# A fused eight-layer block: the residual of its 4-bit layers on TensorE and ScalarE, and other times for the uses of a shared PSUM bank

### What is the reference?

```python
x = x + causal_attention(layernorm(x))        # 16 heads of 8
x = x + ffn(layernorm(x))                     # sqrt((x cos(theta))^2 + (x sin(phi))^2)
x = x + rope_attention(layernorm(x))          # 16 heads of 8, not causal
x = x + ffn(layernorm(x))
x = x + linear_attention_and_mlp(layernorm(x))
x = x + fp4_mlp(layernorm(x))
x = x + query_softmax_attention(layernorm(x))
x = x + fp4_mlp(layernorm(x))

def fp4_quant_dequant(x):                     # blocks of 16 along the features
    scale = maximum(max(abs(xb)) / 6, 1e-12)
    return nearest_of(0, .5, 1, 1.5, 2, 3, 4, 6)(xb / scale) * scale
def fp4_mlp(x):                               # 128 -> 352 -> 128
    h = silu(q(x) @ q(w_gate).T) * (q(x) @ q(w_up).T)
    return q(h) @ q(w_down).T
```

### Which lines change?

In the 4-bit layers TensorE starts each output tile with a product of the identity and the old x, and ScalarE copies the sum back to x; the addition on VectorE is gone. The statistics of the norm move to both sides of the reduction, and the first half's silu moves ahead of the normalisation. In the stream k, v and the feed-forward products get other times, `m_xn` gets a tile of its own, and up to 5 items share a group of square roots instead of 4.

```diff
--- before.py
+++ after.py
@@ -83,7 +83,7 @@
 SHIFT_ROWS = 2
 SHIFT_AT = 96
 LAG = 2
-ROOTS = 4
+ROOTS = 5
 
 
 def root_group(n, items):
@@ -140,7 +140,8 @@
         at(t0 + (0.82 if n else 3.30), "turn", n, 0, 4)
         at(t0 + 0.88, "xT", n)
         at(t0 + 1.06, "q", n)
-        at(t0 + 1.32, "k", n)
+        k_at = 1.68 if n else 1.32
+        at(t0 + k_at, "k", n)
         if n == 0:
             at(t0 + 0.93, "clear", n, 0, 0)
             at(t0 + 1.50, "bias", n)
@@ -149,11 +150,11 @@
             at(t0 + 3.60, "signs", n)
         if n == seqs:
             at(t0 - 6.40, "bias", n)
-        for a in range(2):
+        for a, first in enumerate((1.06, k_at)):
             for i in range(4):
-                at(t0 + 1.17 + 0.44 * a + 0.11 * i, "split", n, a, i)
+                at(t0 + first + (0.11 if n or a == 0 else 0.29) + 0.11 * i, "split", n, a, i)
         at(t0 + 2.20, "half", n, 0, 0)
-        at(t0 + 3.12, "v", n)
+        at(t0 + (3.68 if n else 3.12), "v", n)
         at(t0 + 3.15, "half", n, 0, 1)
         for q in range(QUADS):
             g = QUADS * n + q
@@ -177,14 +178,15 @@
         for t in range(4):
             at(r + 0.68 + 0.06 * t, "mnorm", n, 0, t)
         at(r + 1.10, "mT", n)
-        at(r + 1.34, "mpart", n, 0, 0)
-        at(r + 1.64, "mpart", n, 0, 1)
-        at(r + 1.95, "mtotal", n)
+        parts = (1.84, 3.10) if n < 2 * seqs - 1 else (1.34, 1.64)
+        for half in range(2):
+            at(r + parts[half], "mpart", n, 0, half)
+        at(r + parts[1] + 0.31, "mtotal", n)
         lo, hi = root_group(n, 2 * seqs)
         if n == hi:
-            at(r + 2.25, "mroot", n)
+            at(r + parts[1] + 0.61, "mroot", n)
             for i in range(hi - lo + 1):
-                at(r + 2.65 + 0.4 * i, "madd", lo + i)
+                at(r + parts[1] + 1.01 + 0.4 * i, "madd", lo + i)
     for i in range(late_loads):
         at(5.0 + 0.6 * i, "load", 0, 0, i)
     return [event[2:] for event in sorted(found)]
@@ -245,11 +247,11 @@
 
 
     spare = core["X1"]
-    m_xn = spare[:, 0:4]
-    m_xT = spare[:, 4:8].rearrange("p a c -> p (a c)")
-    m_squares = [spare[:, 8 + 4 * i:12 + 4 * i].rearrange("p a c -> p (a c)").rearrange("p (t c) -> p t c", t=2)
+    m_xn = sb("m_xn", [P, 4, P])
+    m_xT = spare[:, 0:4].rearrange("p a c -> p (a c)")
+    m_squares = [spare[:, 4 + 4 * i:8 + 4 * i].rearrange("p a c -> p (a c)").rearrange("p (t c) -> p t c", t=2)
                  for i in range(2)]
-    m_total = [spare[:, 16 + 4 * i:20 + 4 * i] for i in range(ROOTS)]
+    m_total = [spare[:, 12 + 4 * i:16 + 4 * i] for i in range(ROOTS)]
     angle, turns = [spare[:, 28 + 2 * i:30 + 2 * i].rearrange("p a c -> p (a c)") for i in range(2)]
     m_stats = sb("m_stats", [P, 4, 6])
     m_meanvar = sb("m_meanvar", [P, 4, 2])
@@ -533,7 +535,7 @@
         def lengths(n, q, gq, i):
             lo, hi = root_group(n, items)
             act.wait_ge(m_total_ready, hi + 1)
-            some = spare[:, 16 + 4 * (lo % ROOTS):20 + 4 * (hi % ROOTS)]
+            some = spare[:, 12 + 4 * (lo % ROOTS):16 + 4 * (hi % ROOTS)]
             act.activation(some, some, ACT.Sqrt).then_inc(m_length_ready, hi - lo + 1)
 
         walk({"bias": spread_bv, "half": first_keys, "xT": take_xT, "q": take_q, "k": take_k, "v": take_v,
@@ -1676,7 +1678,18 @@
 
         act.wait_ge(eps_ready, 1)
 
+        def take_gate(s, par, t):
+            n, p = s - GATES + base, (par - GATES) % 2
+            act.wait_ge(gates_ready, per * n + t + 1)
+
+            wait(act, h_done, per * (n - 1))
+            act.activation(silu[p][:, t, :], ps[:, GATE_UP + 2 * t, 0:INNER], ACT.Silu).then_inc(silu_ready, 1)
+
         def step(s, par, on):
+            if on(ADD):
+                n = s - ADD + base
+                act.wait_ge(out_ready, per * (n + 1))
+                act.activation(flat(tiles(X, s - ADD, per)), ps[:, OUT, 0:WX], ACT.Copy).then_inc(added, 1)
             if on(GATES):
                 n, p = s - GATES + base, (par - GATES) % 2
                 act.wait_ge(xT_full, n + 1)
@@ -1697,6 +1710,8 @@
             if on(QUANT_X):
                 act.wait_ge(value_x_ready, s - QUANT_X + base + 1)
                 act.activation(power[:, WH:WIDE], value[:, WH:WIDE], ACT.Abs, scale=MAGIC).then_inc(power_x_ready, 1)
+            if on(GATES):
+                take_gate(s, par, 0)
             if on(NORM):
                 n, p = s - NORM + base, (par - NORM) % 2
                 act.wait_ge(shift_ready, n + 1)
@@ -1706,13 +1721,7 @@
                                           ACT.Identity, bias=shift[p][:, t:t + 1], scale=rstd[p][:, t:t + 1])
                 last.then_inc(xn_ready, 1)
             if on(GATES):
-                n, p = s - GATES + base, (par - GATES) % 2
-                for t in range(per):
-                    act.wait_ge(gates_ready, per * n + t + 1)
-
-                    wait(act, h_done, per * (n - 1))
-                    act.activation(silu[p][:, t, :], ps[:, GATE_UP + 2 * t, 0:INNER], ACT.Silu)\
-                        .then_inc(silu_ready, 1)
+                take_gate(s, par, 1)
             if on(MEASURE):
                 act.wait_ge(meanvar_ready, s + base + 1)
                 act.activation(vare[par][:], meanvar[par][:, :, 1], ACT.Identity, bias=eps[:, 0:1])\
@@ -1772,9 +1781,11 @@
                 wait(pe, added, n)
                 for t in range(per):
                     pe.wait_ge(hT_ready, per * n + t + 1)
+                    pe.matmul(ps[:, OUT, t * P:(t + 1) * P], core["ident"][:], tiles(X, s - DOWN, per)[:, t, :],
+                              start=True, stop=False)
                     for c, (c0, cn) in enumerate(CHUNKS):
                         last = pe.matmul(ps[:, OUT, t * P:(t + 1) * P], hT[t][0:cn, c, :], down[0:cn, c, :],
-                                         start=c == 0, stop=c == 2)
+                                         start=False, stop=c == 2)
                     last.then_inc(out_ready, 1)
             go_ahead(s)
         go(pe, step, part)
@@ -1804,6 +1815,9 @@
                 v.tensor_tensor(h[:, t, :], silu[p][:, t, :], ps[:, GATE_UP + 2 * t + 1, 0:INNER], ALU.mult)\
                     .then_inc(h_done, 1)
 
+            if on(MEASURE):
+                wait(v, meanvar_ready, s + base)
+                v.bn_stats(stats[:, 0, :], xs[:, 0, :]).then_inc(stats_ready, 1)
             if quantises:
                 if on(QUANT_X):
                     v.wait_ge(xn_ready, s - QUANT_X + base + 1)
@@ -1811,24 +1825,16 @@
                     v.wait_ge(h_done, per * (s - QUANT_H + base + 1))
                 v.tensor_reduce(amax[:, blocks], in_blocks(xh[:, some]), AX.X, ALU.max, apply_absolute_value=True)\
                     .then_inc(amax_ready, 1)
-            if on(ADD):
-                n = s - ADD + base
-                old = tiles(X, s - ADD, per)
-                v.wait_ge(out_ready, per * (n + 1))
-                v.tensor_tensor(flat(old), flat(old), ps[:, OUT, 0:WX], ALU.add).then_inc(added, 1)
+            if on(MEASURE):
+                v.bn_stats(stats[:, 1, :], xs[:, 1, :]).then_inc(stats_ready, 1)
             if quantises:
                 v.wait_ge(amax_ready, quants(s))
 
                 wait(v, rounded_ready, quants(s) - 2)
                 block_scales(v, amax[:, blocks], scale_up[:, blocks], scale[par][:, blocks]).then_inc(scales_ready, 1)
-            if on(MEASURE):
-                wait(v, meanvar_ready, s + base)
-                v.bn_stats(stats[:, 0, :], xs[:, 0, :]).then_inc(stats_ready, 1)
             if quantises:
                 v.wait_ge(scales_ready, quants(s))
                 v.reciprocal(inverse[:, blocks], scale_up[:, blocks]).then_inc(inverse_ready, 1)
-            if on(MEASURE):
-                v.bn_stats(stats[:, 1, :], xs[:, 1, :]).then_inc(stats_ready, 1)
             if quantises:
                 v.wait_ge(inverse_ready, quants(s))
             for cols, ready, _, _ in halves:
@@ -1858,6 +1864,8 @@
                                        ALU.max, ALU.subtract).then_inc(level_ready, 1)
             if on(GATES):
                 product(1)
+            if s in (items + 2, items + 3):
+                v.wait_ge(added, base + 4)
             go_ahead(s)
         go(v, step, part)
```

### What does the profiler show before the change?

One profiled execution on the slowest core, in us unless ns is written; L12 is line 12 of the kernel. 1 busy time (PEld: TensorE's weight loads), 2 busy tenths in 40 slices (PEclk: granted clock), 3 DMA queues, 4 the chain that ended last, 5 costly groups with the idle time before them and its releaser, 6 DMA issues. The chain is left out here.

```text
span 1898.8 us, 37763 instructions
## 1 busy us (share of the span) xinstructions
PE 1666.7 (88%) x13213; PEld 973.0 (51%) x13293; DVE 1382.5 (73%) x4060; ACT 1049.3 (55%) x2133; POOL 431.2 (23%) x387
## 2 busy tenths in 40 slices
PE   3899989999999999997699999999998967789666
PEld 1345545543333333332367767766776655557454
DVE  7777777788778887783277667756767478866897
ACT  1566666666767667767444444444443445444553
POOL 6233323432333313301100000000000423210232
PEclk9899999999999999999799999999999988889898
DMA  5344332222322123200000000000000000000000
GB/s 97 66 62 107 68 73 45 56 53 43 51 51 35 31 39 51 51 2 1 0 2 2 2 1 2 2 3 2 2 2 2 1 1 1 1 1 1 6 18 23
DMA packets 56705, 50.00 MB, mean 26 GB/s; under 512 B 9220, under 2 KB 54468, under 8 KB 56516
## 3 DMA queue, kind: packets, MB, share of 16 engines
q1 hardware_dynamic: 53692, 46.45, 12.9%
q10 hardware_dynamic: 2824, 1.11, 0.4%
HBM read 7.10 MB, written 2.10 MB: 5 GB/s over the span
## 5 line engine op out<-in xcount | busy, mean ns | idle before, releaser
L504 ACT ACTIVATE at_probs<-ps 128x512 f32<-128x512 f32 (+1 forms) x864 | 461.7, 580 | 217.2 <-PE ps L623 120.9
L767 DVE TENSOR_REDUCE at_M<-ps 128x1 f32<-128x512 f32 x512 | 330.7, 684 | 80.4 <-PE ps L595 79.3
L595 PE MATMUL ps<-at_KS,at_QS 96*128 96x512 bf16 (+3 forms) x1024 | 323.2, 347 | 27.8 <-DMA at_KS<-at_splitk 18.9
L620 PE MATMUL ps<-at_QS,at_KS 128*128 128x512 bf16 x944 | 301.5, 340 | 10.7 <-ACT at_probs L504 10.5
L762 DVE CUSTOM_DVE_ANT_0 at_masked<-ps,at_mask_row 128x384 bf16<-128x384 f32 (+3 forms) x512 | 228.6, 487 | 67.1 <-PE ps L595 66.2
L640 PE MATMUL ps<-at_probs,at_V 128*9 128x512 f32 (+3 forms) x2048 | 229.4, 520 | 6.8 <-ACT at_probs L504 4.7
L595 PEld LDWEIGHTS ps<-at_KS,at_QS 96*128 96x128 bf16 x1024 | 93.3, 98 | 244.8 <-DVE at_M L767 102.7
L620 PEld LDWEIGHTS ps<-at_QS,at_KS 128*128 128x128 bf16 x1024 | 100.0, 98 | 83.7 <-ACT at_probs L504 26.7
L1287 DVE SCALAR_TENSOR_TENSOR la_phiq<-ps,la_ezq 128x512 f32<-128x512 f32 x64 | 44.2, 690 | 113.3 <-ACT la_ezq L1138 113.3
L849 POOL TENSOR_TENSOR la_rstd<-la_vare,mhalf 128x4 f32<-128x4 f32 x16 | 16.1, 1008 | 417.9 <-DVE la_vare L844 417.9
L623 PE MATMUL ps<-mask_kq,ident 128*128 128x128 bf16 x512 | 98.7, 220 | 10.5 <-issue 4.6
(11 more groups left out here) (262 smaller groups left out, 3417.3 us busy)
## 6 DMA issues: line engine op xcount, KB each, us to landing
at_QS<-at_splitq SPq DMA_DIRECT2D x288, 64.0 KB
at_KS<-at_splitk SPq DMA_DIRECT2D x279, 64.0 KB
out<-X SPq DMA_DIRECT2D x8, 256.0 KB, 2.3
at_QS<-at_nmT ACTq DMA_DIRECT2D x64, 8.0 KB
at_KS<-at_splitk ACTq DMA_DIRECT2D x9, 64.0 KB
w_raw<-fp_weights SPq DMA_DIRECT2D x1, 560.0 KB, 6.2
w_wv<-L_attn_a_wv SPq DMA_DIRECT2D x1, 512.0 KB, 7.4
w_wo<-L_attn_a_wo SPq DMA_DIRECT2D x1, 512.0 KB, 6.1
```

What stands on the lines that cost most here:

```text
L504: act.activation(v(probs[u % 8][:]), v(src), ACT.Exp, scale=layers[layer(n)]["scale"])\
L595: last = pe.matmul(ps[:, FIRST + U % 3, o * stride:o * stride + width], QS[n % 2][0:SHIFT_AT, h, qt * P:(qt + 1) * P], KS[n % 2][0:SHIFT_A ...
L620: last = pe.matmul(ps[:, SECOND + u % 3, c:c + width], KS[n % 2][:, h, kt * P:(kt + 1) * P], QS[n % 2][:, h, 512 - width:512], start=True, ...
L767: v.tensor_reduce(M[gq % 2][:, heads[0]:heads[-1] + 1, qt], src, AX.X, ALU.max).then_inc(max_free, 1)
```

### How fast was the old version?

| | us |
|---|---|
| median of 3 runs (range) | 1898.92 (1897.89 to 1902.79) |
| the profiled execution, its span | 1900.47, 1898.8 |
| busy: TensorE, VectorE, ScalarE, GpSimd | 1666.7, 1382.5, 1049.3, 431.2 |

### What happened to the run time?

Faster: a run takes 1.6% less time than it did.

| | before | after |
|---|---|---|
| median (range), us | 1900.86 (1897.89 to 1902.96) | 1869.67 (1868.65 to 1872.61) |
| span of the profiled execution, us | 1898.8 | 1867.6 |
| ratio to before, 95% interval | | 0.984, [0.982, 0.986] |

The account below looks back on a forecast made before the run. It took TensorE, busy 751 of 800 us, to bound the attention stream, with VectorE pacing part, and a chain through ScalarE's hT copies to limit the 4-bit step. 1899 - 13 (stream) - 7 (4-bit layers) = 1879 us, range 1866 to 1892.

Parts of the forecast that it names:

- Sign: Whole kernel: chances 0.89 faster, 0.07 within 0.3%, 0.04 slower.
- the waits for the shared PSUM bank: Attention stream: TensorE's waits of 7.3, 6.0, 5.5 and 3.9 us, 22.7 in all, mostly vanish; about 13 us come back.
- the 6.0 us that the forecast counted for k's projection: Attention stream: k projection ran into the maxima at the shared bank; 6.0 us of the 22.7 us of waits.
- a discount on the sum: Attention stream: VectorE, busy 80%, paces part of it, so about 13 of 22.7 us come back.
- One group of square roots fewer is small: Attention stream: one group of square roots fewer is small beside the about 13 us from the bank's waits.
- The 4-bit step: 4-bit layers, step of 7.65 us: 0.25 us less per step, times 32 items 8 us; net 7 us.
- the forecast's chain: 4-bit step: GpSimd's rounding, transposes, ScalarE's hT copies, then power; addition's removal lets power start at most some 0.07 us sooner.
- The identity product's cost in the last drain: Last drain of the 4-bit layers: its four passes stand on the path and cost perhaps 1 us.
- ScalarE's added copy: 4-bit layers: the added copy fits into ScalarE's 3 us of idle time.
- The rival, new waits of 2 us an item,: Attention stream: later k and second feed-forward part delay splits, loads, residuals; 32 us less the gains, 1911 us; slower 0.04.

### Why was the prediction right, and where its terms were off?

- **Sign and range were right, the size was short.** Forecast were 1879 us, 20 us less than before (13 from the attention stream, 7 from the 4-bit layers), in a range of 1866 to 1892. Measured were 1869.67 us, 31 less, near the fast end of the range: the ratio is 0.984 [0.982, 0.986]. Both terms were too small: with the stream's half of the change alone the kernel took 18 us less, with the 4-bit half alone 14.
- **The main cause: the waits for the shared PSUM bank in the second attention.** The forecast said that TensorE's waits at the bank would mostly vanish, but that only 13 of their 22.7 us would come back, since VectorE is busy 80%. With the new times of the bank's uses alone the kernel took 1878.5 us (ratio 0.990) and the stream 21 us less, 19 of them in the second attention. TensorE's two waits there, 11.2 us in all, went; an item (one sequence through one attention) without a square root in it takes 55.9 instead of 57.8 us, TensorE is busy 55 us of it in both kernels, and its idle time fell from 2.8 to 1.1 us. VectorE's load took nothing of the gain back. Moving only the two feed-forward products and what hangs behind them, with k and v left, already shortened the stream by 17 us.
- **In the first attention nothing came back.** Its items stayed at 45.1 us, with TensorE busy 43.1 us of them in both kernels: the waits of k and the transposes were exchanged for v's wait for the transpose at a head's end, 5.1 us, and a feed-forward product's, 2.4 us. When v was moved out of that wait too, items took 45.2 to 45.8 us and TensorE waited for VectorE's maxima instead. And 4.9 of the 6.0 us that the forecast counted for k's projection were a single wait behind a group of square roots, not a crowded bank. So a discount on the sum was right, but not for its reason: it was due to the first attention and that one wait, and not to VectorE's load in the second. That 13 came as near to the measured 18 to 21 us as it did is partly luck. What exactly keeps the first attention's items at 45 us is left open.
- **"One group of square roots fewer is small" was right.** Five slots for square roots instead of four, alone, gave a ratio of 0.999 [0.998, 1.001]. Roots themselves are not small: with copies in their place the kernel took 1881.4 us (ratio 0.991). But the longer root of a group of five, and GpSimd's five additions behind it, stand at the end of the stream in the changed kernel and cost it some 4 us: with both moved behind the last item's normalisation the stream was 4.2 us shorter.
- **The 4-bit step: the forecast took the wrong chain for the limit of most steps.** A step is one turn of a 4-bit layer's pipeline. Forecast were 0.25 us a step, 8 us in all; the most frequent step became 0.48 us shorter (7.17 instead of 7.65), and the 34 steps of both layers together 10.3 us. The forecast let the power (a ScalarE instruction in the middle of the step) start only 0.07 us sooner because ScalarE's copies of hT, the transposed hidden values, end just ahead of it. But in the very step of the trace that it read, the power started 0.03 us behind VectorE's values, which it needs. With half of those copies moved behind the power, ScalarE idled 0.32 us there and the step stayed at 7.17 us: the copies were not the limit, VectorE's order was. In steps where TensorE's granted clock fell to half for a part of the time, the forecast's chain does bind: in one of 8.01 us, mean clock 0.79, VectorE waited 1.07 us for the power instead of 0.30. The addition's removal alone gave 0.17 of its 0.41 us, since it had filled part of the wait of the scales for the reduction (1.39 us from start to start with it, 1.19 without). The earlier silu alone gave 0.29 us where 0.20 us of idle time stood in the profile, as the wait also cost the overlap of two instructions, some 0.08 us. The statistics' new places gave 0.03 us.
- **The identity product's cost in the last drain, where the pipeline empties, was forecast as perhaps 1 us and is some 0.4.** From the last rounding to the end it is 9.0 us, before 9.1, but TensorE's granted clock was 0.69 there and before 0.50, so these two don't tell. At nearly the same clock, 0.77 to 0.80, kernels with the identity product took 9.1 us and kernels without it 8.7. ScalarE's added copy fitted into its idle time, as forecast: 0.95 us were left ahead of it.
- **The rival, new waits of 2 us an item,** showed in part, in the first attention only: v waited 0.7 to 1.6 us an item, which cancelled what was gained there.

### What carries over to other kernels?

Where several engines share one in-order bank, look for uses whose times nearly coincide and spread them. In one attention of this kernel the waits came back in full, in the other they were only exchanged for others, though TensorE was busy some 95% of an item in both; so judge each stage by the distance of its items and not by the sum of waits. Ask of a long single wait whether the bank's crowding or a slow reader made it. Read what an instruction waits for in several steps: the chain that sets a step can be another where the granted clock is lower. An instruction taken from an engine is worth the change of the starts around it, not its duration: one that stands between a result and its first reader is partly free. A deferred block of work needs its place in the tail looked at by itself, as it can land on the one path that is left.

### What did the hardware show that was not expected?

- Four VectorE normalisations (128x128, scalars by partition, both sides in SBUF) took 3.98 us beside GpSimd additions of 3.70 us, and 1.12 us when the additions waited for them. Three of the four took 1.28 to 1.30 us each and ended 0.08 us behind an addition; the fourth, behind the last addition, took 0.34. The additions lost nothing: three took 3.70 us beside the normalisations, and they started 1.22 us apart with and without them. The Trainium skill, page "SBUF — State Buffer", section "SBUF: two separate sides", says that a VectorE instruction in a 2-port mode and a GpSimd instruction need the same pair of ports, that the one that starts first has the pair for its whole instruction and that the other is blocked. The trace agrees in that each normalisation ended behind an addition; that these normalisations run in such a mode is not measured here.
- A switch of ScalarE's function table took 1.28 us, and the root began 0.01 us behind it (876.20 + 1.28, 877.49). The Trainium skill, page "ScalarE: Activation LUTs", section "What ACT_TABLE_LOAD costs", gives about 1283 ns for the load, which agrees, and a drain of about 1380 ns more, of which the trace shows nothing here.
- A statistics instruction of 0.29 us between a VectorE product and the reduction that reads it moved the reduction by only 0.02 us (0.64 instead of 0.62 us from start to start).
